# Attention and feed-forward block on eight cores: coordinate pre-activations as matmuls, the first normalisation in two halves, and the second layer in two PSUM banks

## What was changed

Three parts of the program are changed together.

Start: the pre-activations become float16 matmuls of the step numbers (spread by access patterns) with the two rows of the first weight matrix, each as a high and a low part, into six PSUM tiles (four with 128 hidden units, two with the other 64 units of two chunks each). Gelu reads PSUM, with bias and scale, and six Gelus of 128x1024 take the place of eight of 96x1024. The image is loaded in halves on two queues, with two of the three loads of the hidden bias behind the image's half on the SP queue; the qkv weights come in four pieces, and lifting them and taking the high part of the query and key columns moves to GpSimd. The first normalisation's steps are ordered by halves, and the first three projection tiles are cut into `qka`, `qkb` and `qkc` on the first half. The bias of the first pair of heads is loaded as rows 1024 to 3808 first and the other 1024 columns after them. `v0` stands ahead of `m0.0`.

Orders: all four hand-written orders are new.

End: each tile `fb` keeps one half of the positions in each of its two banks. The last tile of the second layer is computed and read out in two halves of 256 columns, as the last tile of the first layer is in its read-out and maximum. The four "below" steps stand after all "above" and "both" steps, GpSimd's two additions wait for both of their inputs, and two of the six stores are issued by ScalarE.

```diff
+HEAD_ROWS = HT // 2 * PITCH
+STEP = 32.0 / (HT - 1)
+WS1 = 33
+HIDDEN = ((0, 0), (0, 1), (1, 0), (0, 2), (0, 3), (1, 1))
...
 PE_ORDER = order("""
-    qkh0.0 qkh1.0 qkh0.1 qk0.0 qk1.0 qk0.1 m0.0 m0.1 m0.2 m0.3 v0 m0.4 m0.5 m0.6 m0.7 v1 ct0 m1.0 m1.1 v2 s0.0 s0.1
...
+    pre0 pre1 pre2 ta0 pre3 mean0.0 pre4 mean0.1 pre5 ta1 tb0 ta2 var0.0 ta3 tb1 rstd0.0 qka0.0 qka1.0 qka0.1 qkb0.0
+    qkb1.0 var0.1 qkb0.1 qkc0.0 rstd0.1 qkc1.0 qkc0.1 qk0.0 qk1.0 qk0.1 v0 m0.0 m0.1 m0.2 m0.3 m0.4 m0.5 m0.6 m0.7
+    qkh1.1 qk1.1 ct0 v1 m1.0 m1.1 m1.2 s0.0 s0.1 s0.2 s0.3 m1.3 m1.4 pv0.0 s0.4 m1.5 pv0.2 m1.6 m1.7 pv0.1 s0.5 m2.0
...
-FINISH = (("above", 0), ("above", 1), ("below", 0), ("both", 2), ("below", 1), ("above", 3), ("both", 4), ("below", 3),
-          ("above", 5), ("below", 5))
-
-WITH_TILE = ("qkh", "v", "m", "ct", "s", "rb", "gsum", "lot", "pa", "pb", "mean", "var", "rstd", "ot", "fa", "fb", "gam")
+FINISH = (("above", 0), ("above", 1), ("both", 2), ("above", 3), ("both", 4), ("above", 5), ("below", 0), ("below", 1),
+          ("below", 3), ("below", 5))
+
+
+PIECES = [(m, f, slice(f * HALF, (f + 1) * HALF)) for m, f in OUTS[:-1]]
+PIECES += [(KC - 1, 1, slice(HALF + n * HALF // 2, HALF + (n + 1) * HALF // 2)) for n in range(2)]
+
+
+def bank_of(n):
+
+    at = PIECES[n][2]
+    return at if n < len(PIECES) - 1 else slice(at.start - HALF, at.stop - HALF)
...
+    def load_bias(eng, p, first, end, done):
+
+        for r in range(RT):
+            src = bass.AP(tab.tensor, tab.offset + 2 * p * PTS + r * PITCH + first, [[1, WD], [PTS, 2], [1, end - first]])
+            eng.dma_start(bias[r * WD:(r + 1) * WD, p % 2, :, first:end], src).then_inc(done, 16)
+
+    def load_x(eng, f):
+        for k in range(KC):
+            eng.dma_start(t[:, k, half(f)], x_v[:, k, half(f)]).then_inc(x_in[f][k], 16)
+
+    def save_table(eng, parts):
+        for c in parts:
+            eng.dma_start(tab.rearrange("h (r c n) -> c h r n", r=2, c=RT)[c], tab_s[c * 32:c * 32 + HEADS, :, :])\
+                .then_inc(S["tab_out"], 16)
...
+            sp.dma_start(w1r, mlp_w1.rearrange("(o k) n -> o k n", o=1)).then_inc(S["w1_in"], 16)
+            column = mlp_b1.rearrange("(n a) -> n a", a=1)
+            sp.dma_start(b1c[:, 0:1], column[0:P]).then_inc(S["mlp_in"], 16)
+            load_x(sp, 1)
+            for rows_b in (slice(0, SEAT), slice(SEAT, P)):
+                sp.dma_start(b1c[rows_b, 1:2], column[P:MLP]).then_inc(S["mlp_in"], 16)
+            sp.wait_ge(S["pads"], 2)
+            sp.dma_start(w2p[:, 0, 0:HEADS], mlp_w2[0:P]).then_inc(S["mlp2_in"], 16)
+            for rows_b in (slice(0, SEAT), slice(SEAT, P)):
+                sp.dma_start(w2p[rows_b, 1, 0:HEADS], mlp_w2[P:MLP]).then_inc(S["mlp2_in"], 16)
+            wqkv = qkv_w.rearrange("(k p) n -> p k n", p=P)
             for k in range(KC):
-                sp.dma_start(t[:, k, :], x_v[:, k, :]).then_inc(x_in[k], 16)
-            sp.wait_ge(S["pads"], 2)
-            sp.dma_start(w2p[:, :, 0:HEADS], mlp_w2.rearrange("(a p) n -> p a n", a=2)).then_inc(S["mlp2_in"], 16)
+                sp.dma_start(wtmp[:, k, 0:2 * C], wqkv[:, k, 0:2 * C]).then_inc(wqkv_in[k], 16)
             for c in range(RT):
                 sp.dma_start(b2c[c * 32:c * 32 + HEADS, :], mlp_b2.rearrange("(p a) -> p a", a=1))\
                     .then_inc(S["mlp2_in"], 16)
-            sp.dma_start(wtmp, qkv_w.rearrange("(k p) n -> p k n", p=P)).then_inc(S["wqkv_in"], 16)
+            sp.dma_start(wtmp[:, :, 2 * C:], wqkv[:, :, 2 * C:]).then_inc(S["wqkv_v_in"], 16)
...
+            save_table(sp, range(RT // 2))
             sp.wait_ge(S["tab_out"], 16 * RT)
-            load_bias(sp, 0, range(RT // 2))
-            load_bias(sp, 1, range(RT))
+            load_bias(sp, 0, HEAD_ROWS, ROW, bias_in[0])
+            load_bias(sp, 0, 0, HEAD_ROWS, bias_rest)
+            load_bias(sp, 1, 0, ROW, bias_in[1])
...
-        for c in range(1, TCH, 2):
-            pre_chunk(pool, nc.gpsimd, c)
-
-        for s, (k, a) in enumerate(PARTS):
-            if s == KC:
-                for f in range(2):
-                    remainder(pool, nc.gpsimd, 0, f, 0, "xl_pool")
-            pool.wait_ge(S["lifted"], 1 + s // KC)
+        def high_weights(k):
+            src, high, _ = weight_views(k, 0)
+            pool.wait_ge(wqkv_in[k], 16)
+            nc.gpsimd.tensor_scalar(src, src, WS, None, ALU.mult).then_inc(S["lifted"], 1)
+            pool.wait_ge(S["lifted"], k + 1)
+            nc.gpsimd.tensor_copy(high, src).then_inc(S["wh_ready"], 1)
+
+        def low_weights(k, a):
             src, high, rest = weight_views(k, a)
+            pool.wait_ge(S["wh_ready"], PARTS.index((k, a)) + 1)
             nc.gpsimd.tensor_tensor(rest, src, high, ALU.subtract).then_inc(S["wl_ready"], 1)
 
-        pool.wait_ge(S["tab_made"], TCH)
+        high_weights(0)
+        high_weights(1)
+        high_weights(2)
+        for k in range(KC):
+            low_weights(k, 0)
+        remainder(pool, nc.gpsimd, 0, 0, 0, "xl_pool")
+        pool.wait_ge(S["wqkv_v_in"], 16)
+        nc.gpsimd.tensor_scalar(wtmp[:, :, 2 * C:], wtmp[:, :, 2 * C:], WS, None, ALU.mult).then_inc(S["lifted"], 1)
+        remainder(pool, nc.gpsimd, 0, 1, 0, "xl_pool")
+        for k in range(KC):
+            low_weights(k, QKC)
...
+        def hidden_inputs(q):
+
+            b, n = HIDDEN[q]
+            buf, done = taken(pe, ("pre", q))
+            if q == 0:
+                pe.wait_ge(S["iotas"], 2)
+                pe.wait_ge(S["w1_ready"], 1)
+            parts = (slice(0, SEAT), slice(SEAT, P)) if b else (slice(0, P),)
+            for e in range(2):
+                for k in range(2):
+                    for i, to in enumerate(parts):
+                        c = 2 * (len(parts) * n + i) + e
+                        step = steps[:, c * TDY:(c + 1) * TDY].unsqueeze(2) if k == 0 else steps.unsqueeze(1)
+                        last = nc.tensor.matmul(buf[to, half(e)], w1p[:, k, P:MLP] if b else w1p[:, k, 0:P],
+                                                step.to_broadcast([WS1, TDY, PITCH]), start=k == 0, stop=k == 1)
+            last.then_inc(done, 1)
+
+        def table_first(n):
+
+            q = HIDDEN.index((0, n))
+            if n == 0:
+                pe.wait_ge(S["mlp2_in"], 16 * (RT + 3))
+            read(pe, ("pre", q))
+            for e in range(2):
+                c = 2 * n + e
+                g = 32 * (c % RT)
+                nc.tensor.matmul(acc[g:g + 32, c // RT, :], w2p[:, 0, :], hid[q][:, half(e)], start=True, stop=False)
+
+        def table_rest(n):
+            q = HIDDEN.index((1, n))
+            read(pe, ("pre", q))
+            for e in range(2):
+                for i in range(2):
+                    c = 4 * n + 2 * i + e
+                    g, of = 32 * (c % RT), seat(i)
+                    last = nc.tensor.matmul(acc[g:g + 32, c // RT, :], w2p[of, 1, :], hid[q][of, half(e)], start=False,
+                                            stop=True)
...
+        def project_part(s, p, part):
+
+            buf, _ = taken(pe, ("qk", s, p)) if part == 0 else (tiles[PLACE["qk", s, p][0]], None)
+            at = (s * PAIRS + p) * P
+            for n, (w, x_s, k) in enumerate(terms):
+                if n // KC != part:
+                    continue
+                if (s, p, part) == (0, 0, 0):
+                    pe.wait_ge(S["wh_ready"], k + 1)
+                    pe.wait_ge(S["xh_ready"], k + 1)
+                elif (s, p, part) == (0, 0, 1):
+                    pe.wait_ge(S["wl_ready"], k + 1)
+                elif (s, p, part, k) == (0, 0, 2, 0):
+                    normalised(0, 0)
+                nc.tensor.matmul(buf[:, half(0)], w[:, k, at:at + P], xn[:, x_s, k, half(0)],
+                                 start=n == 0, stop=n == len(terms) - 1)
...
-        def second_layer(f, ms):
-            bufs = [taken(pe, ("fb", m, f)) for m in ms]
+        def second_layer(pieces):
+
+            bufs = []
+            for n in pieces:
+                m, f, at = PIECES[n]
+                if f == 0:
+                    buf, done = taken(pe, ("fb", m))
+                else:
+                    buf, done = tiles[PLACE["fb", m][0]], S["fb_done"]
+                if n == len(PIECES) - 1:
+                    read(pe, ("fb", m))
+                bufs.append((m, f, at, buf[:, bank_of(n)], done))
             for k in range(FK):
-                n = f * FK + k
                 for s in range(2):
-                    pe.wait_ge(S[("hh_ready", "hl_ready")[s]], n + 1)
-                    for m, (buf, done) in zip(ms, bufs):
-                        last = nc.tensor.matmul(buf[:, 0:HALF], w2t[:, k, m * P:(m + 1) * P], h[n][:, s, :],
+                    pe.wait_ge(S[("hh_ready", "hl_ready")[s]], bufs[0][1] * FK + k + 1)
+                    for m, f, at, buf, done in bufs:
+                        src = h[f * FK + k][:, s, at.start - f * HALF:at.stop - f * HALF]
```

(134 more changed lines are left out.)

218 lines of the change are left out of this document (88 added, 130 removed).

## The computation

```python
# x: (8, 384, 32, 32) f32; 8 heads of 48; N = 1024 positions
def conv(x, qkv_w, qkv_b, proj_w, proj_b, w1, b1, w2, b2):
    tokens = x.reshape(b, c, n).transpose(0, 2, 1)
    q, k, v = split_heads(tokens @ qkv_w + qkv_b)
    rel = (coords[:, None, :] - coords[None, :, :]) / 31           # 2 numbers for each pair of positions
    bias = gelu(rel @ w1 + b1) @ w2 + b2                           # 2 -> 192 -> 8 heads
    attn = softmax(q * 48 ** -0.5 @ k.T + bias)
    return from_tokens((attn @ v) @ proj_w + proj_b)

def bitlinear(x, W, b):                                            # W to signs, by group of rows
    y = x @ sign(W - group_mean(W)).T + b
    return clip(y * 128 / (max(abs(y)) + 1e-5), -128 + 1e-5, 128 - 1e-5)    # max over one image; images 5..7 give 0

x = x + conv(layernorm_over_channels(x), ...)
t = to_tokens(x)
t = t + bitlinear(gelu(bitlinear(layernorm(t), W1, b1)), W2, b2)   # 384 -> 1536 -> 384
```

## Where the time went without the edit

| | before |
|---|---|
| time, median of 3 (lowest to highest) | 362.83 us (362.02 to 362.83) |
| profiled execution: its time, span of its slowest core | 362.04 us, 360.3 us |
| spans of the eight cores | 357.1 to 360.3 us |
| PE busy | 312.9 us, 87% |
| DVE (VectorE) busy | 274.8 us, 76% |
| ACT (ScalarE) busy | 195.8 us, 54% |
| POOL (GpSimd) busy | 106.9 us, 30% |
| moved by DMA | 26.50 MB |

### Its profile

The page is one execution under the profiler, slowest core; times in us unless marked ns, Lnnn a source line. Parts: engine busy times, 40 slices in busy tenths (PEclk is TensorE's granted clock), DMA queues, the critical chain, the costliest instruction groups (busy, mean ns, idle before and its releaser), DMA issues.

```text
span 360.3 us, 4510 instructions; the slowest of 8 cores (357.1 to 360.3 us)
## 1 busy us (share of the span) xinstructions
PE 312.9 (87%) x1696; PEld 123.8 (34%) x1696; DVE 274.8 (76%) x402; ACT 195.8 (54%) x253; POOL 106.9 (30%) x97
## 2 busy tenths in 40 slices
PE   0458968999999998999899999789999999898960
PEld 0117323442322332232232433234354554543420
DVE  6987777769669677988989799645719775599947
ACT  3646330154455374667768777886543665696020
POOL 6805520022022022288603887165002010000003
PEclk9995998999999999999899999999989999999995
DMA  6919999100000892807944600000000000000004
GB/s 120 268 21 220 240 213 194 5 0 1 2 0 1 162 217 58 264 1 132 208 95 140 191 2 1 2 0 2 0 0 2 0 2 0 2 2 0 0 0 175
DMA packets 11941, 26.50 MB, mean 74 GB/s; under 512 B 6864, under 2 KB 8912, under 8 KB 10896
## 3 DMA queue, kind: packets, MB, share of 16 engines
q1 hardware_dynamic: 9616, 24.22, 28.8%
q10 hardware_dynamic: 2304, 2.00, 2.5%
HBM read 24.47 MB, written 1.70 MB: 73 GB/s over the span
## 4 chain that ended last, share of the span: by engine, by line
PE 63%; DVE 10%; ACT 10%; DMA 8%; issue 4%; ACTq 2%; SPq 2%; DVEq 0%
PE acc L693 11%; PE ring L760 9%; PE ring L778 9%; PE ring L677 8%; DMA bias<-tab 6%; PE ring L627 6%; PE ring L740 5%; PE ring L659 4%; PE ring L647 4%; ACT zp L866 3%; ACT xn L904 3%; DMA bias<-L_conv_mlp_b 2%; PE acc L584 2%; DVE ring L1043 2%; ACTq L853 1%
## 5 line engine op out<-in xcount | busy, mean ns | idle before, releaser
L1043 DVE CUSTOM_DVE_ANT_1 ring<-ring,bias 128x1024 f32<-128x1024 f32 x64 | 77.6, 1239 | 11.7 <-PE ring L659 9.8
L866 ACT ACTIVATE zp<-zp 128x1024 f32<-128x1024 f32 x64 | 66.1, 1050 | 22.4 <-issue 10.4
L693 PE MATMUL acc<-zp,v 128*64 128x512 f32 x256 | 68.8, 620 | 2.6 <-ACT zp L866 2.6
L561 POOL TENSOR_TENSOR zp<-zp,bias 128x1024 f32<-128x1024 f32 x16 | 37.8, 2362 | 107.5 <-ACT zp L859 107.5
L1050 DVE TENSOR_TENSOR zp<-ring,bias 128x1024 f32<-128x1024 f32 x48 | 58.0, 1220 | 10.0 <-PE ring L677 8.9
L677 PE MATMUL ring<-qk 64*128 64x512 f16 x384 | 53.8, 382 | 0.5 <-DVE zp L1050 0.2
L659 PE MATMUL ring<-qk 64*128 64x512 f16 x128 | 35.5, 384 | 6.6 <-DVE qk L1020 2.3
L627 PE MATMUL ring<-xn,room 128*128 128x512 f16 x144 | 34.3, 387 | 0.7 <-DVE xn L363 0.7
L760 PE MATMUL ring<-xn,room 128*128 128x512 f16 x144 | 31.7, 379 | 0.0
L677 PEld LDWEIGHTS ring<-qk 64*128 64x128 f16 x384 | 17.1, 95 | 37.2 <-issue 12.5
L859 ACT ACTIVATE zp<-ring 128x1024 f32<-128x1024 f32 x16 | 16.4, 1023 | 18.6 <-PE ring L677 16.9
(11 more groups left out here) (149 smaller groups left out, 436.7 us busy)
## 6 DMA issues: line engine op xcount, KB each, us to landing
bias<-tab SPq DMA_DIRECT2D x14, 952.0 KB, 18.5
room<-L_ffn_W SPq DMA_DIRECT2D x2, 2304.0 KB, 11.0
bias<-tab ACTq DMA_DIRECT2D x2, 952.0 KB, 16.2
room<-L_conv_qkv_w SPq DMA_DIRECT2D x1, 1728.0 KB, 11.8
t<-x SPq DMA_DIRECT2D x3, 512.0 KB, 7.2
out<-t SPq DMA_DIRECT2D x6, 256.0 KB, 2.0
qk<-L_conv_proj_w SPq DMA_DIRECT2D x2, 288.0 KB, 5.2
qk<-ct ACTq DMA_DIRECT2D x16, 1.0 KB
```

The lines of the kernel that those rows point to most:

```text
L561: nc.gpsimd.tensor_tensor(scores, scores, score_bias(u, j), ALU.add).then_inc(S["pool_added"], 1)
L693: last = nc.tensor.matmul(acc[SEAT * hh:SEAT * (hh + 1), f, :], v[:, j, 2 * p + hh, :], zp[:, (u * NT + j) % Z, hh, :], start=first, stop= ...
L866: nc.scalar.activation(probs(u, j), probs(u, j), ACT.Exp, scale=SCALE).then_inc(S["p_ready"], 1)
L1043: nc.vector.tensor_tensor_reduce(out=image(buf[:, :]), in0=image(buf[:, :]), in1=max_bias(u, hh, i), scale=1.0, scalar=-3.0e38, op0=ALU.ad ...
```

## Forecast, written ahead of the run

The prediction took the first pair's bias to bind the first maximum and TensorE the attention; 9.3 + 2 - 1.5 + 1.4 + 0.7 + 0.8 = 12.7 us turned 362.8 into about 350 us, range 344 to 357 us.

## Measured

New time over old: 1.0585, so slower.

| | before | after |
|---|---|---|
| time, median of 4 (lowest to highest) | 362.69 us (362.02 to 362.83) | 383.62 us (382.64 to 385.43) |
| ratio, 95% interval | | 1.0585 (1.0551 to 1.0618) |
| profiled execution: its time, span of its slowest core | 362.04 us, 360.3 us | 382.64 us, 380.9 us |
| PE busy | 312.9 us, 87% | 332.6 us, 87% |
| DVE busy | 274.8 us, 76% | 256.8 us, 67% |

The kernel is 5.9% slower; the forecast was 3.5% faster. Three events cut both spans into the same pieces: the first score product, the first matmul of the first layer, and the end of the span.

The account below looks back on a forecast made before the run.

Parts of the forecast that it names:

- The first three projection tiles some 12 us sooner: At the start: pre-activations off VectorE and GpSimd and a projection beginning with half the positions bring these tiles some 12 us sooner.
- The table's return at 25 us: At the start: Gelu waits for hidden biases queued behind part of the image, so the table returns at about 25 us.
- Then the bias binds: First pair's bias sets the first maximum; 2784 of 3808 columns, going first, take 15.3 us: about 40.5 us, 9.3 us sooner.
- The 2 us promised for `v0` ahead of the maxima: First value projection, now ahead of the first maximum, gives 2 us more, as the attention behind is bound by TensorE.
- New orders, 1.5 us: 1.5 us taken off the gain for the new orders, which may fit less well.
- The end, 2.9 us: No second-half wait for the read-out 1.4 us, halved last read-out and maximum 0.7 us, regrouped finishing steps and stores 0.8 us.
- The prediction's way to a slower kernel: Table 5 us later, first maximum about 52 us, orders costing 4 us, end winning 2.9 us: about 366 us; slower 0.06.

## Review

### Why the prediction was wrong

The main cause is a later start, and the next is orders that leave TensorE waiting longer. Of the 20.6 us by which the span grew, 14.8 us had been lost when the first score product began (84.38 instead of 69.55 us) and 7.1 us more by the first layer; the end gave back 1.3 us. Both causes were run by themselves: the new start and end with the old orders took 376.18 us, 13.9 us more than the kernel before, and the new orders in the kernel before took 376.39 us, 14.1 us more. Their prices don't add up: both together cost 20.9 us.

**"The first three projection tiles some 12 us sooner": this step failed most.** They were done at 60.3 us, where the kernel before had done them by 48.7 us: 11.6 us later, and the first row maximum waited for them. They began 5.9 us later (40.75 against 34.90 us) and took 5.7 us longer (19.5 against 13.8 us for the same 54 matmuls). The later beginning comes from TensorE's single order, in which pre-activations, table, mean and variance now stand behind each other: the first half's variance, which the projection needs, ran at 33.63 us instead of 26.87 us. Two costs in that stream were run one at a time. One is the tiny loads: Gelu started 7.3 us later than before, and TensorE waited until 17.25 us, 3.5 us later than before, for output biases that its matmuls don't use. Issuing the hidden-layer loads ahead of the image and dropping that second wait took 6.3 us off the first row maximum and 3.9 us off the time (379.75 us). The other is TensorE's rate, which was half: four table matmuls took 1.92 us at 17.25 us and 1.05 us at 34.61 us. With idle matmuls in front and no load moved, the same four took 1.05 us at once, the first maximum came 6.4 us sooner and the kernel took 380.5 us, 3.1 us less. The projection itself was longer because its first 15 matmuls took 6.42 us, 0.43 us each, with a granted clock of 0.66 in 40 to 50 us (96 of the same shape later take 20.88 us, 0.22 us each), and because the second half's pieces waited for their own normalisation; how much each of the two costs was not run. The prediction costed what left VectorE and GpSimd, and gave the same work no duration on TensorE.

**The table's return at 25 us: wrong.** The prediction saw that Gelu waits for biases queued behind the image and still put the table back at about the old time. The bias loads were issued at 41.66 instead of 26.01 us, by the same two costs. The first maximum did not wait for them, but the load of the second pair's bias was then still running when the first maxima went into the keys: that transfer took 6.38 us, and from the instruction on ScalarE that writes its source to the first score product it was 7.5 us instead of 4.5 us.

**"Then the bias binds": wrong.** The first maximum was to wait for the first pair's bias and so to come at 40.5 us, 9.3 us sooner. The bias's first part landed by about 56 us, 8 us before the first maximum at 64.17 us, which waited for the projection and for `v0`, the first value projection, 3.09 us right ahead of it. Loading the first 2784 columns first therefore bought nothing here. The 2 us promised for `v0` ahead of the maxima were not run by themselves; the new orders, which hold it, brought the first score product 3.2 us later in the kernel before, and not sooner.

**New orders, 1.5 us: mis-sized.** They cost 14.1 us alone and about 7 us on top of the new start (383.62 - 376.18 = 7.4 us). From the first score product to the first layer TensorE is busy as long as before (199.90 against 199.72 us), and it is idle 14.1 instead of 7.1 us (medians of the eight cores); with the new start and the old orders it is idle 7.1 us too, so the added idle time is the orders'. With the late loads cut short in both, the new orders were still 9.5 us slower than the old, so 14.1 - 9.5 = 4.6 us goes with the large loads. Transfers of 1 or 2 KB that fall into them fit that: with the new orders they take 6.4 to 11.6 us on the chains of waits, against a median of 2.1 us for the sums, and with the loads cut short no transfer is on the chain. What is left is waits between the engines: 4.6 us of TensorE's added idle time stay, and 2.3 us ahead of the first score product. Which pairs of instructions they lie between was not found. The prediction read the attention as bound by TensorE, from 237.17 busy us of 250, and took it that a new order could do little to it. But a high busy share shows that the old order fitted, not that any order would.

**The end, 2.9 us: right in sign, less than half in size.** From the second layer's first matmul to the first finishing step it took 33.8 instead of 35.4 us, 1.6 us won of the 2.1 us that the prediction put on the second half's missing wait for the first half's read-out and on the halved last read-out and maximum. The finishing itself, for which 0.8 us more had been promised, took 10.3 instead of 9.9 us: GpSimd's two additions now end it, and the first of them, beside VectorE's "below" steps, took 4.14 us instead of 1.70 us.

The prediction's way to a slower kernel, a late table, a late first maximum and orders of 4 us, came to 366 us. Each part was larger (the bias loads 15.7 us late and not 5, the maximum at 64 us and not 52, the attention 7.1 us longer and not 4), and its link was another: it let the first maximum wait for the bias, and the maximum waited for the projection.

Open: why the two costs add up to less than their sum; and both repairs of the start together, or with the old orders, were not tried.

### What to carry to other kernels

Work that moves onto an engine must be priced in that engine's own order and at the rate it has there, together with what now stands behind it; what the old engines get rid of is only half of the sum. Give each wait exactly the loads that its instruction reads, and issue loads of a few hundred bytes ahead of those of hundreds of kilobytes: here two such waits cost about 6 us at the first row maximum. A hand-tuned order is tuned to the waits of the kernel that it was made for, so a new one is tried alone, in the old kernel, before it is shipped with another change, and judged by the idle time that it leaves on the busiest engine.

### What the runs showed of the hardware

TensorE was busy almost without a gap from 17.25 us on, 16.75 of the 17 us from 17 to 34 us, after a wait of 6.64 us, and ran at half rate almost to the end of that stretch: 0.48 us for a table matmul there and 0.26 us at 34.61 us. With 28 recorded matmuls of 128x128 on constants between 10.53 and 16.65 us, it had the full rate at 16.65 us. Why the stream itself did not bring the full rate sooner stays open. After the stream TensorE waited 2.98 us, and the projection from 40.75 us on ran at half rate again; with the matmuls on constants it did so too, after a wait of 3.23 us. The granted clock's column shows 1.00 for 17 to 34 us, so in that stretch the rate is to be read from the length of the same instruction at two places. The Trainium skill, "TensorE: Matmul & The Clock Gate", section "Wait — 56ns, not 53.3ns?", gives 426.7 ns from start to start for 512 columns at 1.2 GHz and 215.7 ns at 2.4 GHz; the traces agree, with 6.42 / 15 = 0.43 us for the changed kernel's first projection matmuls and 20.88 / 96 = 0.22 us for the first layer's.

Transfers of 1 or 2 KB on ScalarE's queue took 6.4 to 7.7 us while loads of hundreds of kilobytes ran on the SP queue, three times the median of 2.1 us. With the new orders in the kernel before, the longest landing of the sums took 11.5 us, and 3.4 us once the late loads were cut short. The Trainium skill, "DMA: Bandwidth & Descriptors", section "Queues, rings and completion order", says that each DMA engine drains a whole packet from one queue before it turns to another; the long landings fit that, but no run here shows single packets.

An addition of 128x512 on GpSimd took 1.70 us in the kernel before; in the changed kernel the one beside VectorE's last four steps took 4.14 us and the one after them 1.26 us. That was seen in two profiles and not isolated, and the profile's spans on GpSimd are rough.
